# A decay scan's constant operand moved from SBUF into a PSUM bank

## The edit

The scan reads its constant from PSUM bank 7, which VectorE fills once by a copy of the identity, four times side by side; before, GpSimd filled the SBUF tile by four copies. The ring of the attention has 7 banks. The router product `down(0)`, the first of the feed-forward part, moves from behind score 2 of the last sequence to behind score 4, goes to bank 7, and waits until all scans are done. The first LoRA layer's hidden products use banks 6 and 7 for the first sequence, and 2 and 3 after it as before.

```diff
-    RING = 8
+    RING = 7
...
-        ident4 = r["norm_out"][1]
+        eyes = psum[RING]
...
-                    uses += [("v", b + 1, 0), ("v", b + 1, 1)] if n else [("down", 0, 0)]
+                    uses += [("v", b + 1, 0), ("v", b + 1, 1)] * n
...
-            hid_home = [2, 3]
+            hid_home, early_home = [2, 3], [6, 7]
...
-                return [(("hid", b, m), hid_home[(b + m) % 2]) for m in range(KH)]
+                return [(("hid", b, m), (hid_home if b else early_home)[(b + m) % 2]) for m in range(KH)]
...
-        USES = [(use, n % RING) for n, use in enumerate(ATT_USES)] + lora_uses()
+        USES = [(use, n % RING) for n, use in enumerate(ATT_USES)]
+        USES.insert(ATT_USES.index(("score", LAST, 5)), (("down", 0, 0), RING))
+        USES += lora_uses()
...
-                        dve.wait_ge(eyes_set, T)
+                        dve.wait_ge(eyes_set, 1)
                     w = group(b, k)[:, k % PER, :]
-                    dve.tensor_tensor_scan(w, w, ident4[:, :], 0.0, ALU.mult, ALU.add).then_inc(decay_ready, 1)
+                    dve.tensor_tensor_scan(w, w, eyes[:, :], 0.0, ALU.mult, ALU.add).then_inc(decay_ready, 1)
...
+                dve.tensor_copy(by_chunk(eyes[:, :]), over(r["ident"][:, :], 1, [P, T, P])).then_inc(eyes_set, 1)
                 dve.memset(start[:, :], 0.0).then_inc(blank, 1)
...
-                for t in range(T):
-                    pool.tensor_copy(ident4[:, t * P:(t + 1) * P], r["ident"][:, :]).then_inc(eyes_set, 1)
...
                 def down(b):
                     pe.wait_ge(h_ready, B + b - 1)
+                    if b == 0:
+                        pe.wait_ge(decay_ready, B * NH)
...
-                        if k == 2:
-                            if n:
-                                values(b + 1)
-                            else:
-                                down(0)
+                        if k == 2 and n:
+                            values(b + 1)
...
+                        if k == 4 and not n:
+                            down(0)
```

## What the kernel has to compute

```python
# attention, 8 heads, DK = 128, DV = 32
alpha = sigmoid((h @ Wg + bg) / 16.0)              # one decay per token and head
def step(state, inp):
    qt, kt, vt, at = inp
    state = at[..., None, None] * state + kt[..., None] * vt[:, :, None, :]
    return state, einsum('bhk,bhkv->bhv', qt, state)
...
out = out * sigmoid(h @ Wog) @ Wo
# feed-forward, twice (128 -> 512, relu, 512 -> 128)
gates = softmax(x @ Rw)                            # 3 experts of rank 8
z = einsum('bsd,edr->ebsr', x, A) * gates
y = x @ W + b + einsum('ebsr,erh->bsh', z, Bm) / 8
```

## Baseline

| | |
|---|---|
| median of 3 runs | 548.68 us (547.04 to 550.98) |
| the profiled execution | 549.05 us, span 547.1 us |
| TensorE busy | 509.8 us (93%) |
| VectorE busy | 408.8 us (75%) |
| ScalarE busy | 327.3 us (60%) |
| GpSimd busy | 192.4 us (35%) |
| from 310 to 340 us: TensorE, VectorE, GpSimd | 28.86, 27.81, 16.60 of 30 us |
| granted TensorE clock, mean | 0.982 |

### Profiler output for the unedited kernel

One profiled execution on the slowest core, in us unless ns is written; L12 is line 12 of the kernel. 1 busy time (PEld: TensorE's weight loads), 2 busy tenths in 40 slices (PEclk: granted clock), 3 DMA queues, 4 the chain that ended last, 5 costly groups with the idle time before them and its releaser, 6 DMA issues.

```text
span 547.1 us, 9260 instructions
## 1 busy us (share of the span) xinstructions
PE 509.8 (93%) x3304; PEld 391.0 (71%) x3304; DVE 408.8 (75%) x1019; ACT 327.3 (60%) x599; POOL 192.4 (35%) x245
## 2 busy tenths in 40 slices
PE   8589989998999999989998999999999979999995
PEld 6458866876787778866666666666666658888884
DVE  6886988697859773748999989898989964554433
ACT  4878868677875879545544454445444435556541
POOL 3511630133022012105446474555646553344311
PEclk9889999999999999989999999999999989999998
DMA  8500000000003000005433232333333000000101
GB/s 291 180 1 1 1 0 1 1 2 1 1 0 140 1 1 0 2 17 190 118 124 108 80 108 89 99 100 106 113 119 114 7 1 2 20 21 19 40 19 40
DMA packets 18607, 31.15 MB, mean 57 GB/s; under 512 B 2400, under 2 KB 13152, under 8 KB 18432
## 3 DMA queue, kind: packets, MB, share of 16 engines
q1 hardware_dynamic: 17504, 30.00, 17.2%
q10 hardware_dynamic: 1056, 0.52, 0.3%
HBM read 28.19 MB, written 2.33 MB: 56 GB/s over the span
## 4 chain that ended last, share of the span: by engine, by line
PE 43%; DVE 4%; ACT 4%; issue 2%; POOL 2%; DMA 1%; POOLq 0%; DVEq 0%; ACTq 0%
PE bank L1928 9%; PE bank L2007 6%; PE bank L165 5%; PE bank L167 4%; PE bank L166 4%; PE bank L1940 3%; PE bank L1974 3%; PE bank L1962 2%; PE bank L241 2%; PE bank L1999 1%; DVE att_prob L1412 1%; PE bank L1949 1%; ACT att_qT L1765 1%; PE bank L2015 1%; ACT h_hi L247 1%
## 5 line engine op out<-in xcount | busy, mean ns | idle before, releaser
L1066 PE MATMUL bank<-ffn_g_hi,w_hi 128*128 128x512 f32 x288 | 116.8, 405 | 0.1
L1067 PE MATMUL bank<-ffn_g_lo,w_hi 128*128 128x512 f32 x288 | 114.0, 396 | 0.0
L1412 DVE TENSOR_TENSOR_SCAN att_prob<-att_prob,norm_out 128x512 f32<-128x512 f32 x64 | 97.1, 1522 | 5.5 <-DMA att_prob<-cut_rows 5.5
L607 DVE TENSOR_TENSOR ffn_g_lo<-ffn_full,ffn_g_hi 128x512 fp32r<-128x512 f32 x96 | 67.1, 699 | 27.2 <-ACT ffn_full L853 25.9
L1928 PE MATMUL bank<-att_qT,h_full 128*128 128x512 f32 x128 | 68.3, 618 | 0.0
L1066 PEld LDWEIGHTS bank<-ffn_g_hi,w_hi 128*128 128x128 f32 x288 | 54.3, 188 | 13.8 <-issue 1.7
L1792 ACT COPY att_qT<-bank 128x512 f32<-128x512 f32 x64 | 36.5, 585 | 45.0 <-PE bank L167 42.2
L1067 PEld LDWEIGHTS bank<-ffn_g_lo,w_hi 128*128 128x128 f32 x288 | 54.3, 189 | 11.7
L1604 POOL TENSOR_TENSOR att_vw<-att_v,att_prob 128x128 f32<-128x128 f32 x64 | 34.6, 548 | 67.9 <-DVE att_prob L1412 67.9
L853 ACT ACTIVATE ffn_full<-bank,cols 128x512 f32<-128x512 f32 x64 | 44.3, 698 | 20.8 <-PE bank L1067 14.5
L1423 DVE TENSOR_TENSOR att_prob<-bank,att_prob 128x512 f32<-128x512 f32 x64 | 42.8, 669 | 10.8 <-PE bank L1928 10.5
(11 more groups left out here) (230 smaller groups left out, 1168.1 us busy)
## 6 DMA issues: line engine op xcount, KB each, us to landing
att_prob<-cut_rows SPq DMA_DIRECT2D x32, 512.0 KB, 4.7
att_wide<-cum_rows SPq DMA_DIRECT2D x64, 48.0 KB, 1.9
out<-att_vw SPq DMA_DIRECT2D x7, 256.0 KB, 2.3
x<-in_x SPq DMA_DIRECT2D x3, 512.0 KB, 12.7
w_raw<-in_w_all SPq DMA_DIRECT2D x1, 1152.0 KB, 9.3
w_raw<-in_w_all SPq DMA_DIRECT2D x1, 768.0 KB, 10.3
v_raw<-in_v_all SPq DMA_DIRECT2D x1, 576.0 KB, 5.7
x<-in_x ACTq DMA_DIRECT2D x2, 256.0 KB, 3.3
```

Of the source, the lines that this page charges most:

```text
L607: dve.tensor_tensor(lo, full[j % 4][:, :], hi.bitcast(F32), ALU.subtract).then_inc(low, 1)
L1066: pe.matmul(acc, w[0], x[0], start=start, stop=False)
L1067: return pe.matmul(acc, w[0], x[1], start=False, stop=stop)
L1412: dve.tensor_tensor_scan(w, w, ident4[:, :], 0.0, ALU.mult, ALU.add).then_inc(decay_ready, 1)
```

## Expected

The prediction took TensorE alone as the chain from about 295 to 422 us. Its terms, -6.7 - 1.5 + 0.7 = -7.5 us, gave a forecast of 541 us, range 536.5 to 546.

## Timing with the edit

Change in run time: -2.4%.

The kernel after takes 536.72 us in the median of 4 runs (536.02 to 537.58), against 549.83 us for the kernel before in the same series (547.04 to 551.4). The ratio is 0.9764, with a 95% interval of 0.9733 to 0.9794: 13 us, or 2.4%, faster. The profiled executions have spans of 547.1 us before and 534.6 us after.

A forecast was written before the change was run, and what follows sets the result against it.

The forecast's parts named there:

- one hole per sequence: TensorE's chain in the attention, about 295 to 422 us: its only hole is before output projection L1974, 6.7 us in six times.
- 1.6 + 0.8 = 2.4 us: Before the output projection: the 2.87 us scan loses 1.6 us and the gate about 0.8 us, more than L1974's 1.5 us wait.
- Slow each other: VectorE's scan and GpSimd's products: both slow down when both work from SBUF; the scan took 2.87 us against 1.22 us.
- 17 us less VectorE work: VectorE's 64 scans: some 1.25 us each, 0.27 us less per scan, nearly all of it off the chain.
- The wait for the gate: TensorE's wait before output projection L1974 for GpSimd's gate product: it goes, -6.7 us.
- The start: Start of the attention: scans and GpSimd's products in the chain give -1.5 us; VectorE's copy into the bank costs +0.7 us.
- The ring of seven: Banks of the attention: seven should cost nothing, as a bank is mostly free two uses before its claim.
- The feared wait for scores not yet weighed: TensorE at claims of the shorter ring: 1 us in each of eight sequences, no gain, 556 us; slower by over 1% 0.05.
- The router product: The moved router product: it still comes before its reader; no gain was put in the sum.

## Review

### Why the prediction was right, and what it left out

**The main cause.** The kernel is 13 us faster mostly because the scan no longer holds up GpSimd, so that the output gate is ready when TensorE comes for it: with the scan's operand put back into SBUF alone the kernel took 546.1 us against 536.7, a difference of 9.4 us. The rest, 3.8 us by the medians, comes with the router product's move out of the ring of banks. The measured 536.7 us lies only 0.2 us inside the forecast range of 536.5 to 546 us, because this second gain was no part of the forecast sum.

**What bounds the attention.** The prediction said that TensorE alone is the chain there, with one hole per sequence, and that the hole, named "issue", ends with GpSimd's gate product. That holds. With that product left out of the kernel before, and the scans still at a mean of 1492 ns, the period fell from 25.5 to 24.16 us and the kernel took 539.7 us. The prediction had the gate ready 1.6 + 0.8 = 2.4 us earlier; from the start of GpSimd's join to the end of the gate product it is 1.9 us (6.51 to 4.65 us), which is still more than TensorE's wait of 1.14 us.

**How the scan and GpSimd hinder each other.** The prediction expected the stretching to go when one input of the scan comes from PSUM. It did: the longest of 64 scans fell from 2870 to 1221 ns. The expected 1.25 us for a scan was measured as 1.21 us, and the expected 17 us less VectorE work as 20 us. "Slow each other" was loose: the scan that began 0.05 us after a GpSimd product of 1.85 us took 2.87 us, its own 1.22 us plus nearly all of the product's, while that product, a median of 1.84 us in both kernels, lost nothing. By these times the later one stands still until the first has nearly ended. The Trainium skill, "SBUF — State Buffer", section "Who interferes with whom", has the same: a VectorE instruction with two SBUF inputs contends with a GpSimd instruction that reads SBUF, over an exclusive lock, and one with at most one SBUF input does not, outside VectorE's two-port modes. The trace agrees, with 2.87 us in the one case and 1.21 us in the other beside the same 1.8 us product.

**The wait for the gate, expected -6.7 us.** The right term, and too small. In each sequence with a full wait the gain was 1.38 us (25.54 to 24.16 us): 1.14 us of wait, and 0.24 us that the projection takes longer right behind a wait (2.02 against 1.78 us). The first to the sixth projection gained 6.0 us, and the first wait, 2.0 us, went as well: 8.0 us for this term. The end of the attention gave another 1.0 us, the part of it that came back with the operand alone put back into SBUF. One wait stayed, 1.15 us in the last sequence.

**The start, expected -1.5 us and +0.7 us.** The copy into the bank cost 0.65 us: the first operation of ScalarE that waits for VectorE's fills began 4.45 us behind the start of VectorE's last product of the stage before, in place of 3.80 us. The first projection came 2.1 us earlier in all. Its wait was 1.97 us of that, so the rest of the start gave about 0.8 us in place of 1.5 us (-2.1 = -1.97 - 0.8 + 0.65). That term was too large, which hid a part of what the wait's term lacked.

**The ring of seven, expected to cost nothing.** Nearly so. With operand and router product both undone and only the ring of 7 left, the kernel took 551.0 us against 549.9, 0.1 to 0.6% more by the interval; a longer wait for the router, 3.85 against 2.79 us, is in that. The feared wait for scores not yet weighed came once, in the start of the attention: 1.33 us in the kernel after, and 3.32 us with operand and router product both undone in the ring of 7; no later sequence shows one. The kernel before has 0.59 us there. What it costs by itself stays open.

**The router product, the term that was left out.** The prediction only asked whether the moved product would still be in time for its reader, and gave the move no gain. It should have asked who claims its bank next. Before, that was the first state product of the last sequence, and TensorE sat idle 2.8 us until the router's small operations had read the bank. The granted clock was then 0.79 and 0.64 of full in the two following stretches of 3 us, where the kernel after shows 1.00. That end of the attention is 4.1 us shorter now, 3.0 us of it with the router product and 1.0 us with the scan's operand. The kernel with slow scans and the router product in its own bank was 3.8 us faster than the kernel before by the medians (0.3 to 0.8% by the interval); putting the product back into the ring of 7 cost 5.4 us. So the time forecast, 541 us, was 4 us too high mostly for this reason. With the product back in the ring of 7 the kernel took 542.1 us. That this lies 1 us from the forecast is partly luck: the wait's term was 1.3 us too small and the end's 1.0 us missing. Against that stand 0.7 us too much for the start, the 1.1 us of the ring of 7 and its longer wait, and 1.1 us by which the kernel before was slower than the 548.7 us that the forecast started from. Whether the product's own bank or its later place gives the gain was not tried apart; the wait is by name one for the bank.

### What to carry to other kernels

When VectorE and GpSimd both work from SBUF and one of their instructions is now and then longer by just the other's length, move a constant input of VectorE's instruction to PSUM; look for the gain not in VectorE's busy time but at what waits for GpSimd. In a ring of buffers, go through the next claimer of each bank for each long-held use, not only through the readers. A small use that is read by a chain of short operations is better off outside the ring; here that was worth 3.8 to 5.4 us.

### What the runs showed of the hardware

A hole of TensorE sometimes cost more than its length, and its length did not decide when. The busy times by stretch of the kernel before, at the router's wait (us, busy us of TensorE's matmuls, its weight loads, VectorE, ScalarE and GpSimd, each with its count, then the granted clock, the DMA share and GB/s):

```profile
437.00:440.00 3.00, 0.80 (x2) 0.00 (x0) 1.49 (x6) 1.95 (x3) 2.94 (x6) 1.00 0.00 0
440.00:443.00 3.00, 2.41 (x7) 1.73 (x8) 2.80 (x5) 0.00 (x0) 2.82 (x6) 0.79 0.00 0
443.00:446.00 3.00, 3.00 (x16) 2.46 (x15) 1.74 (x4) 0.00 (x0) 0.00 (x0) 0.64 0.03 5
446.00:449.00 3.00, 2.31 (x17) 1.78 (x16) 2.71 (x12) 2.09 (x4) 0.09 (x1) 1.00 0.00 0
```

After 2.79 us without a matmul TensorE was busy again, but a part of the next 6 us was granted at the lower level. In the kernel before without the gate product the hole at the same place was also 2.79 us, and the granted clock stayed at 1.00. Two kernels had the router product back in the ring of 7, and the hole was 3.85 us in both. With the scan's operand in PSUM the granted clock was then 0.50 from 431 to 437 us, and from the end of the hole to the next output projection it took 5.75 us; with the operand in SBUF the clock stayed at 1.00, and the same matmuls took 3.09 us. So the lower clock cost 2.7 us there. A hole of 1.86 us, in the start of the attention of the kernel without the gate product, had the clock at 0.50 from 258 to 261 us behind it. In the kernel after, the hole of 1.15 us at the end of the attention left it at 1.00. Why equal holes end differently stays open, and one execution of each kernel has a trace, so a difference of one or two us between two of these kernels can be the clock's. The Trainium skill, "TensorE: Matmul & The Clock Gate", section "Part 1: The HAM clock gate", says that the clock depends on how busy TensorE has lately been, with 1.2 and 2.4 GHz as its two levels. The rows show stretches at both, 0.50 and 1.00, and the falls named here came behind holes, though not behind every hole.

Also not expected: the scan takes the same time from either memory, 1.19 us from SBUF when undisturbed and 1.19 us from PSUM at its shortest.
